# Layer norm spread over three engines, gate logits in column groups, and a new order of the first loads, in a one-core attention and mixture-of-experts kernel

## The chip, the cores and the metric

The kernel runs on one core of one Trainium2 chip. The metric is the device time of one execution in microseconds, the median of several runs. The core has TensorE (PE, with its weight loads as PEld), VectorE (DVE), ScalarE (ACT), GpSimd (POOL) and SyncE (SP), which here only issues DMA transfers.

## The reference

For x of shape (4, 1024, 256), with 16 heads of 16 and 8 experts of which each token takes 2:

```python
xn = _layernorm(x, axis=-1)
# attention
q, k, v = xn @ W_q.T, xn @ W_k.T, xn @ W_v.T          # per head, 16 heads of 16
attn = einsum('bihd,bjhd->bhij', q, k) * decay / 4     # decay: gamma_h ** (i - j), causal, no softmax
y = einsum('bhij,bjhd->bihd', attn, v)                 # normed per batch and head, then * gn_weight + gn_bias
attn_out = yn @ W_o.T
# experts
logits = xn @ gate_w.T + gate_b                        # 4096 x 8
probs = softmax(logits); the top 2 are kept as gates
h = relu(xn @ w1[e] + b1[e]); ye = h @ w2[e] + b2[e]
out = x + attn_out + sum over the 2 experts of gate * ye
```

## The kernel before

The 4096 tokens are 32 tiles of 128 (NT), tile n being tokens on the partitions and 256 features along them. The program is written engine by engine; the order on each engine is the order of the code, and semaphores tie the engines together. It has four stages.

The head. Eight groups of four tiles are loaded into `xn`. VectorE computes mean and variance of each tile (bn_stats, bn_aggr), ScalarE the root, VectorE the reciprocal and the normalised tiles into `x_grp`. TensorE transposes them (L633), ScalarE copies the transposed tiles out of PSUM (L446) and copies `x_grp` back into `xn` (L448). TensorE multiplies with the 8 gate columns (L641), ScalarE copies the 8x512 logits (L454), TensorE turns them back with four small transposes (L650) and VectorE adds the gate bias (L915). ScalarE and GpSimd also split the projection weights into a high and a low part (L467, L404).

Routing. On VectorE alone, a chain of some 45 dependent instructions finds each token's two experts and the row that each pair gets in `xs_rows`, a buffer in HBM sorted by expert. `rows_done` ends it. TensorE takes part with one pair of matmuls (L802), and does the first projections (L679, L692) and transposes of chunk 0 beside it.

Chunks. A loop over 32 chunks of 128 tokens computes the attention. For chunk i TensorE takes, in this order: query projection of i+1 (L692), key transposes of i+1 (L711), the state product of i (L741), the transposes of x of chunk i+2 (L670), query transposes of i+1 (L717), state sums (L764), the inner product (L753), scores of i+1 (L730), key and value projection of i+2 (L679). The scores of chunk 0 stand ahead of the loop and wait for `rows_done`. Beside the loop GpSimd scatters each token's two copies to `xs_rows`.

Experts. 39 slots of 256 rows (NS) go through two layers (L825, L623), and results are added by scatter to `sum_rows`, an HBM buffer that starts as a copy of x.

The sync engine issues nearly all transfers, all on one queue (q1 on the page). In the order of its program: x of group 0, constants, gate weights and bias, x of groups 1 to 7, group-norm constants, three projection weights; then x of chunks 0 and 1 into `x_chunk`, 39 stores of `spare_rows` that fill all of `xs_rows` (258 KB each, a loop at L309), the copy of x into `sum_rows` (L311, 4 MB inside HBM), and after `rows_done` three transfers each for the pairs of chunk 0 and 1 (`pair_chunk` of 256 KB, `pair_info` and `row_chunk` of 2 and 1 KB) and x of chunks 2 and 3 (128 KB each). The store loop waits for `spare`, which GpSimd gives once it has written the spare row numbers into `spare_rows` (L399).

Of the kernel before, what the change touches and what calls it, by code (L numbers as in the profile page):

```python
# [29 lines left out]
ALU = mybir.AluOpType  # L30
# [21 lines left out]
GRP = 4  # L52
NG = NT // GRP
# [64 lines left out]
def build(nc, where, x, wq_t, wkv_t, wo_t, gn, gate_t, gate_b, w1, w2, b1, b2, const, out):  # L118
# [9 lines left out]
    with ExitStack() as ctx:  # L128
# [35 lines left out]
        gate_w = sb("gate_w", [P, KC, E])  # L164
# [15 lines left out]
        w_raw = [ff(KC * cols) for cols in (D, 2 * D, D)]  # L180
        x_grp = ff(2, GRP, D)
        x_grp_t = ff(2, KC, GRP * P)
        logit_t = sb("logit_t", [E, 2, GRP * P])
# [3 lines left out]
        rstd = sb("rstd", [P, 2, GRP])  # L187

# [6 lines left out]
        after_route = ff.at  # L195

        ff.at = 0
# [5 lines left out]
        assert ff.at <= after_route  # L203
        ff.at = early
        s_f = ff(NB, HB * P)
        assert ff.at <= after_route
        ff.at = after_route
# [50 lines left out]
        for name in (  # L258
            "consts_in gn_in wq_in wkv_in wo_in small_in w_split_h w_split_l zeroed spare_rows_out "
            "x_in0 x_in1 x_in2 x_in3 x_in4 x_in5 x_in6 x_in7 "  # L260
            "ln_stats ln_var ln_std ln_rstd ln_xg ln_t_psum ln_t_sb ln_logit_psum ln_logit_t ln_back_psum ln_logit ln_xn "
# [14 lines left out]
        def _(sp):  # L276
# [4 lines left out]

            ln_load(0)
# [6 lines left out]
            for k, (src, name) in enumerate(((wq_t, "wq_in"), (wkv_t, "wkv_in"), (wo_t, "wo_in"))):  # L289
                sp.dma_start(w_raw[k].rearrange("p (k n) -> p k n", k=KC),  # L290
                             src.rearrange("(k p) n -> p k n", p=P)).then_inc(s[name], 16)
# [12 lines left out]
            sp.wait_ge(s["ln_xn"], 1)  # L304
# [11 lines left out]
            sp.wait_ge(s["ln_xn"], NG)  # L316
# [77 lines left out]
        def _(pool):  # L394
            nc.gpsimd.memset(spare_rows[:], 0.0).then_inc(s["zeroed"], 1)
# [5 lines left out]
            for n, dst in enumerate((wq, wkv, wo)):  # L401
                pool.wait_ge(s["w_split_h"], n + 1)
                flat = dst[:].rearrange("p s k n -> p s (k n)")
                nc.gpsimd.tensor_tensor(flat[:, 1], w_raw[n], flat[:, 0].bitcast(F32), ALU.subtract).then_inc(s["w_split_l"], 1)  # L404

# [30 lines left out]
        def _(act):  # L436
# [3 lines left out]

            def ln_copies(g, par):
# [5 lines left out]
                act.wait_ge(s["ln_xg"], g + 1)  # L447
                nc.scalar.activation(xn[:, bass.ds(g * GRP, GRP), :], x_grp[:, par], ACT.Copy).then_inc(s["ln_xn"], 1)  # L448

            def ln_logit_copy(g, par):  # L450
                act.wait_ge(s["ln_logit_psum"], g + 1)

                wait(act, s["ln_back_psum"], g - 1)
                nc.scalar.activation(logit_t[:, par], ps[0:E, 4 + par, :], ACT.Copy).then_inc(s["ln_logit_t"], 1)  # L454

            def step(g, par):
                if within(g + 1, NG):
                    ln_std(g + 1, 1 - par)
                if within(g, NG):
                    ln_copies(g, par)  # L460
                if within(g - 1, NG):
                    ln_logit_copy(g - 1, 1 - par)

            def proj_weight_high(n):
                dst, name = ((wq, "wq_in"), (wkv, "wkv_in"), (wo, "wo_in"))[n]
# [3 lines left out]
            for g in range(-1, NG + 1):  # L469
                step(g, g % 2)  # L470
                if g >= NG - 3 and g < NG:
                    proj_weight_high(g - (NG - 3))
# [143 lines left out]
        def _(pe):  # L616
            pe.wait_ge(s["consts_in"], 16)
# [644 lines left out]
```

## Time and profile before

| | |
|---|---|
| median of 3 runs | 773.83 us (773.81 to 775.23) |
| the profiled execution | 776.25 us |
| its span in the profile | 774.4 us |
| TensorE busy | 723.4 us, 93% of the span |
| VectorE, ScalarE, GpSimd busy | 76%, 65%, 36% |
| granted TensorE clock, mean | 0.971 of full |

The span is the time from the first to the last instruction in the profile; the profiled execution's own time is 1.85 us longer. The granted clock has two levels, 1.2 and 2.4 GHz (0.5 and 1.0 in the rows). A row of the timeline says when an instruction or a run of equal ones (xN) started and how long it took, and in brackets for how long its engine had been idle before and what released it.

### The profile page before, as it was taken

The numbers are of one execution on the slowest core, as the hardware profiler recorded it, in microseconds if no ns is written. First come the engines' busy times: TensorE is split into PE (matmuls) and PEld (weight loads), VectorE is DVE, ScalarE is ACT, GpSimd is POOL, SyncE is SP. The second block draws the span as 40 slices with busy tenths as digits, with TensorE's granted clock in tenths as the row PEclk, the third lists the DMA queues.
The fourth block names the chain that finished last, engine by engine and source line by source line (L and its number), as shares of the span: only waits on it lengthen the run. The fifth ranks groups of instructions, "written<-read, shape, count | busy, mean of one in ns | idle before, by whom it ended". The sixth has DMA issues, their size and how long they took to land.

```text
span 774.4 us, 20048 instructions
## 1 busy us (share of the span) xinstructions
PE 723.4 (93%) x6588; PEld 672.0 (87%) x6588; DVE 585.5 (76%) x1025; ACT 499.8 (65%) x881; POOL 278.5 (36%) x223
## 2 busy tenths in 40 slices
PE   2957999999999789999999999999999999999957
PEld 1426888888888689999999999999999999999957
DVE  5867788878888677778777787777778878778545
ACT  2842434443444666877878778788787787877780
POOL 0012533333332023443543534435345354353320
PEclk9987999999999798999999999999999999999989
DMA  8994443333335575888888988888888788886249
GB/s 287 364 354 154 147 122 102 109 123 109 102 109 195 237 227 147 216 254 200 242 243 204 258 227 222 253 193 247 231 219 256 210 236 242 207 250 171 34 117 332
DMA packets 89047, 157.85 MB, mean 204 GB/s; under 512 B 26496, under 2 KB 66560, under 8 KB 78976
## 3 DMA queue, kind: packets, MB, share of 16 engines
q1 hardware_dynamic: 74720, 138.87, 55.5%
q0 software_dynamic: 14304, 18.69, 14.9%
q8 instruction: 13, 0.21, 0.1%
q14 instruction: 10, 0.08, 0.0%
HBM read 111.67 MB, written 37.37 MB: 192 GB/s over the span
## 4 chain that ended last, share of the span: by engine, by line
PE 88%; DVE 5%; issue 3%; DMA 2%; ACT 1%; POOL 0%; SPq 0%; POOLq 0%; DVEq 0%; ACTq 0%
PE ps L825 29%; PE ps L623 27%; PE ps L679 7%; PE ps L730 5%; PE ps L753 4%; PE ps L692 3%; PE ps L703 2%; PE ps L877 2%; PE ps L741 2%; PE ps L764 2%; PE ps L641 2%; PE ps L717 1%; PE ps L711 1%; DMA xn<-x 1%; PE ps L670 1%
## 5 line engine op out<-in xcount | busy, mean ns | idle before, releaser
L825 PE MATMUL ps<-arena_r 128*128 128x256 f32 x1872 | 235.9, 287 | 4.7 <-DVE arena_r L1114 3.9
L825 PEld LDWEIGHTS ps<-arena_r 128*128 128x128 f32 x1872 | 232.2, 196 | 5.2 <-issue 5.2
L623 PE MATMUL ps<-arena_r 128*128 128x256 f32 x1872 | 233.8, 285 | 0.0
L623 PEld LDWEIGHTS ps<-arena_r 128*128 128x128 f32 x1872 | 226.8, 192 | 0.3 <-DVE arena_r L1155 0.3
L426 POOL TENSOR_TENSOR fence_out<-eps_col 128x1 f32<-128x1 f32 x39 | 78.7, 2017 | 281.8 <-DVE arena_f L1127 281.8
L480 ACT ACTIVATE arena_r<-arena_f 128x2048 fp32r<-128x2048 f32 x78 | 145.5, 1921 | 4.6 <-DMA arena_f<-w 4.6
L428 POOL DMA_INDIRECT sum_rows<-arena_f,pair_slot x78 | 124.3, 1594 | 18.1 <-issue 16.7
L562 ACT ACTIVATE arena_f<-ps,arena_f 128x256 f32<-128x256 f32 x156 | 64.8, 472 | 94.8 <-PE ps L825 71.7
L1143 DVE TENSOR_TENSOR arena_r<-arena_f,arena_r 128x2048 fp32r<-128x2048 f32 x39 | 89.4, 2292 | 34.6 <-ACT arena_r L480 34.6
L1155 DVE TENSOR_TENSOR arena_r<-arena_f,arena_r 128x512 fp32r<-128x512 f32 x78 | 55.6, 713 | 57.2 <-ACT arena_r L570 57.0
L1053 DVE TENSOR_TENSOR arena_f<-ps,cst 128x512 f32<-128x512 f32 x128 | 84.6, 683 | 17.9 <-PE ps L730 17.9
L1139 DVE TENSOR_TENSOR arena_r<-arena_f,arena_r 128x2048 fp32r<-128x2048 f32 x39 | 89.1, 2284 | 1.6 <-ACT arena_r L480 1.6
L414 POOL DMA_INDIRECT xs_rows<-pair_chunk,row_chunk x64 | 62.6, 978 | 20.4 <-issue 20.1
L496 ACT ACTIVATE arena_f<-ps 128x256 f32<-128x256 f32 x32 | 12.3, 384 | 86.3 <-DVE arena_f L1041 86.3
L562 ACT ACTIVATE pair_chunk<-ps,arena_f 128x256 f32<-128x256 f32 x156 | 65.6, 474 | 3.2
L1155 DVE TENSOR_TENSOR arena_r<-pair_chunk,arena_r 128x512 fp32r<-128x512 f32 x78 | 50.5, 689 | 13.5 <-ACT arena_r L570 13.5
L679 PE MATMUL ps<-wkv,arena_r 128*128 128x512 f32 x192 | 54.4, 420 | 1.0 <-DVE arena_r L1034 1.0
L679 PEld LDWEIGHTS ps<-wkv,arena_r 128*128 128x128 f32 x192 | 34.4, 193 | 17.6 <-issue 11.8
L570 ACT ACTIVATE arena_r<-arena_f 128x512 fp32r<-128x512 f32 x78 | 49.4, 633 | 0.0
L730 PE MATMUL ps<-arena_f 32*128 32x256 f32 x512 | 37.6, 409 | 9.1 <-DVE rows L1019 9.1
L412 POOL TENSOR_TENSOR fence_out<-eps_col 128x1 f32<-128x1 f32 x32 | 6.2, 193 | 109.6 <-DMA row_chunk<-rows 109.5
L570 ACT ACTIVATE arena_r<-pair_chunk 128x512 fp32r<-128x512 f32 x78 | 45.0, 633 | 0.0
(132 smaller groups left out, 823.6 us busy)
## 6 DMA issues: line engine op xcount, KB each, us to landing
arena_f<-w SPq DMA_DIRECT2D x78, 1024.0 KB, 6.6
xs_rows<-spare_rows SPq DMA_DIRECT2D x39, 258.0 KB, 4.1
arena_f<-xs_rows SPq DMA_DIRECT2D x39, 258.0 KB, 3.8
pair_chunk<-xn SPq DMA_DIRECT2D x32, 256.0 KB, 2.6
arena_f<-b SPq DMA_DIRECT2D x39, 128.0 KB, 4.2
xn<-x SPq DMA_DIRECT2D x8, 512.0 KB, 8.6
x_chunk<-xn SPq DMA_DIRECT2D x32, 128.0 KB
arena_f<-sum_rows SPq DMA_DIRECT2D x8, 512.0 KB, 7.6
```

What stands on the lines that cost most here:

```text
L426: nc.gpsimd.tensor_tensor(fence_out[:, 0:1], eps_col[:], eps_col[:], ALU.add).then_inc(s["fence"], 1)
L428: nc.gpsimd.indirect_dma_start(sum_rows, bass.IndirectOffsetOnAxis(ap=pair_slot[:, par, j:j + 1], axis=0), ys[:, j * D:(j + 1) * D], None, ...
L480: nc.scalar.activation(parts_[par][:, 0], raw[par], ACT.Copy).then_inc(s[f"w{k + 1}_h"], 1)
L562: last = nc.scalar.activation(h_f[hp][:, o * SLOT:(o + 1) * SLOT], ps[:, 2 + hp, o * SLOT:(o + 1) * SLOT], ACT.Relu, bias=b1_slot[:, par, ...
L570: nc.scalar.activation(h_r[:, 0, hp * 2 * SLOT:(hp + 1) * 2 * SLOT], h_f[hp], ACT.Copy).then_inc(s["h_h"], 1)
L623: last = pe.matmul(out_ap, lhs(a), rhs(b), start=start and n == 0, stop=stop and n == 2, **kw)
L679: last = pe.matmul(ps[:, 4, :], xt[:, par, a, k * P:(k + 1) * P], wkv[:, b, k, :], start=(m == 0 and k == 0), stop=(m == 2 and k == KC - 1))
L825: last = pe.matmul(ps[:, 2 + hp, o * SLOT:(o + 1) * SLOT], w1_r[par][:, a, at:at + P], xs_r[:, b, k * SLOT:(k + 1) * SLOT], start=(m == 0 ...
L1053: V.tensor_tensor(s_f[:, g].rearrange("p (h i) -> p h i", h=HB), ps[:, g, :].rearrange("p (h i) -> p h i", h=HB), C["causal"].unsqueeze(1) ...
L1139: V.tensor_tensor(w1_r[par][:, 1], w1_raw[par], w1_r[par][:, 0].bitcast(F32), ALU.subtract).then_inc(s["w1_l"], 1)
L1143: V.tensor_tensor(w2_r[par][:, 1], w2_raw[par], w2_r[par][:, 0].bitcast(F32), ALU.subtract).then_inc(s["w2_l"], 1)
L1155: V.tensor_tensor(h_r[:, 1, cols], h_f[hp], h_r[:, 0, cols].bitcast(F32), ALU.subtract).then_inc(s["h_l"], 1)
```

## The change

It does five things, all in the head.

1. Layer norm in place. Of a group's four tiles VectorE now normalises tile 0, ScalarE tile 1 (Identity with scale rstd and bias -mean*rstd, which VectorE computes in `ln_shift`), GpSimd tiles 2 and 3, each in `xn` itself. The buffer `x_grp` and the copy back are gone.
2. Gate logits in four column groups. The gate weights are padded with zeros to 32 columns; each tile of a group has a matmul of 128 columns of its own, whose result goes to 32 partitions of its own. One ScalarE copy of 128x128 takes them out.
3. The logits are turned back by one matmul against selected columns of the identity, for all four tiles, into a region of one PSUM bank; VectorE adds the bias once for all 32 tiles.
4. The loads are issued in another order: the identity apart from the other constants, weights between groups of x, gate bias, wo and the group-norm constants last.
5. The weight splits stand between the groups (after groups 2, 4 and 6), in the order wkv, wq, wo, and the spare row numbers are written behind GpSimd's tiles of group 3. `s_f` lies at another address.

```diff
@@ sync
             ln_load(0)
-            sp.dma_start(cst[:], const).then_inc(s["consts_in"], 16)
-            sp.dma_start(gate_w[:], gate_t.rearrange("(k p) e -> p k e", p=P)).then_inc(s["small_in"], 16)
+            sp.dma_start(cst[:, 0:P], const[:, 0:P]).then_inc(s["ident_in"], 16)
+            ln_load(1)
+            sp.wait_ge(s["gate_zero"], 1)
+            sp.dma_start(gate_w[:, :, 0:E], gate_t.rearrange("(k p) e -> p k e", p=P)).then_inc(s["small_in"], 16)
+            weights_in(0)
+            ln_load(2)
+            weights_in(1)
+            ln_load(3)
+            sp.dma_start(cst[:, P:], const[:, P:]).then_inc(s["consts_in"], 16)
+            for g in range(4, NG):
+                ln_load(g)
             sp.dma_start(gate_bias[:], gate_b.rearrange("(a e) -> a e", a=1).to_broadcast([P, E])).then_inc(s["small_in"], 16)
-            for g in range(1, NG):
-                ln_load(g)
+            weights_in(2)
             sp.dma_start(gn_sb[:], gn).then_inc(s["gn_in"], 16)
...
-            sp.wait_ge(s["ln_xn"], 1)
+            for name in ("ln_xn_v", "ln_xn_a", "ln_xn_p"):
+                sp.wait_ge(s[name], 1)
             tokens_stage(0, 0)
             tokens_stage(1, 1)
             sp.wait_ge(s["spare"], 1)
@@ gpsimd
-            pool.wait_ge(s["consts_in"], 16)
-            pool.wait_ge(s["zeroed"], 1)
-            nc.gpsimd.tensor_copy(spare_rows[:, :, D:D + 1], C["spare_no"].unsqueeze(2)).then_inc(s["spare"], 1)
...
+            def ln_norm(g, par):
+                pool.wait_ge(s["ln_rstd"], g + 1)
+                for t in (2, 3):
+                    last = nc.gpsimd.tensor_scalar(xn[:, g * GRP + t], xn[:, g * GRP + t], mean_var[:, par, t, 0:1], rstd[:, par, t:t + 1],
+                                                   ALU.subtract, ALU.mult)
+                last.then_inc(s["ln_xn_p"], 1)
...
+            for g in range(NG):
+                ln_norm(g, g % 2)
+                if g in (2, 4):
+                    proj_weight_low(g // 2 - 1)
+                if g == 3:
+                    pool.wait_ge(s["consts_in"], 16)
+                    pool.wait_ge(s["zeroed"], 1)
+                    nc.gpsimd.tensor_copy(spare_rows[:, :, D:D + 1], C["spare_no"].unsqueeze(2)).then_inc(s["spare"], 1)
+            proj_weight_low(2)
@@ scalar
+            def ln_norm(g, par):
+                act.wait_ge(s["ln_shift"], g + 1)
+                nc.scalar.activation(xn[:, g * GRP + 1], xn[:, g * GRP + 1], ACT.Identity,
+                                     scale=rstd[:, par, 1:2], bias=ln_shift[:, par, 1:2]).then_inc(s["ln_xn_a"], 1)
...
-                act.wait_ge(s["ln_xg"], g + 1)
-                nc.scalar.activation(xn[:, bass.ds(g * GRP, GRP), :], x_grp[:, par], ACT.Copy).then_inc(s["ln_xn"], 1)
...
+                if within(g, NG):
+                    ln_norm(g, par)
                 if within(g - 1, NG):
-                    ln_logit_copy(g - 1, 1 - par)
+                    ln_copies(g - 1, 1 - par)
+                if within(g - 2, NG):
+                    ln_logit_copy(g - 2, par)
@@ tensor
                 for k in range(KC):
-                    last = pe.matmul(ps[0:E, 4 + par, :], gate_w[:, k, :], x_grp_t[:, par, k, :], start=(k == 0), stop=(k == KC - 1))
+                    for t in range(GRP):
+                        last = pe.matmul(ps[t * EC:(t + 1) * EC, 6 + par, 0:P], gate_w[:, k, :], x_grp_t[:, par, k, t * P:(t + 1) * P],
+                                         start=(k == 0), stop=(k == KC - 1), skip_group_check=True)
...
-                for t in range(GRP):
-                    last = pe.transpose(ps[:, 6 + par, t * E:(t + 1) * E], logit_t[:, par, t * P:(t + 1) * P], ident[0:E, 0:E])
+                pe.matmul(ps[:, 5, g * GRP * E:(g + 1) * GRP * E], logit_t[:, par], ident.rearrange("p (t e) -> p t e", t=GRP)[:, :, 0:E],
+                          start=True, stop=True, skip_group_check=True).then_inc(s["ln_back_psum"], 1)
@@ vector
+                nc.vector.scalar_tensor_tensor(ln_shift[:, par], mean_var[:, par, :, 0], -1.0, rstd[:, par], ALU.mult, ALU.mult).then_inc(s["ln_shift"], 1)
+                nc.vector.tensor_scalar(xn[:, g * GRP], xn[:, g * GRP], mean_var[:, par, 0, 0:1], rstd[:, par, 0:1],
+                                        ALU.subtract, ALU.mult).then_inc(s["ln_xn_v"], 1)
...
+            dve.wait_ge(s["ln_back_psum"], NG)
+            nc.vector.tensor_tensor(logits[:], ps[:, 5, 0:NT * E].rearrange("p (t e) -> p t e", t=NT),
+                                    gate_bias[:].unsqueeze(1).to_broadcast([P, NT, E]), ALU.add).then_inc(s["ln_logit"], 1)
```

What this does to the lists of two engines. GpSimd's program ahead of the first scatter was this (the arena_f memset clears `v_pad`):

```order
L395 MEMSET spare_rows 128x516
L396 MEMSET arena_f 128x1024
L399 COPY spare_rows<-cst 128x2 [waits zeroed,consts_in]
L404 ISA
L404 TENSOR_TENSOR wq<-arena_f,wq 128x512 [waits w_split_h]
L404 TENSOR_TENSOR wkv<-arena_f,wkv 128x1024 [waits w_split_h]
```

and is now this, up to the copy that lets the stores of spare rows begin:

```order
L411 TENSOR_SCALAR xn<-xn,mean_var,rstd 128x256 [waits ln_rstd]
L411 TENSOR_SCALAR xn<-xn,mean_var,rstd 128x256
L418 TENSOR_TENSOR wkv<-arena_f,wkv 128x1024 [waits w_split_h]
L411 TENSOR_SCALAR xn<-xn,mean_var,rstd 128x256 [waits ln_rstd]
L411 TENSOR_SCALAR xn<-xn,mean_var,rstd 128x256
L427 COPY spare_rows<-cst 128x2 [waits zeroed,consts_in]
```

The copy into `spare_rows` has moved from the third place behind eight tiles of layer norm (groups 0 to 3; those of groups 2 and 3 are shown) and the split of wkv. ScalarE's program, on which that split waits, has in the new kernel at the same place:

```order
L463 ACTIVATE std<-mean_var,eps_col 128x4 [waits ln_var]
L467 ACTIVATE xn<-xn,ln_shift,rstd 128x256 [waits ln_shift]
L475 ACTIVATE arena_f<-ps 128x512 [waits ln_t_psum] x2
L481 ACTIVATE logit_t<-ps 128x128 [waits ln_logit_psum]
L496 ACTIVATE wkv<-arena_f 128x1024 [waits wkv_in]
```

The split of wkv there stands behind the root of group 3, the tile of group 2, the copies of group 1 and the logits of group 0; before, the splits began after group 5.

## Rows read from the trace of the kernel before

**Rows 1.** The page: span, and TensorE's granted clock in 40 slices.

```profile
span 774.4 us, 20048 instructions
PEclk9987999999999798999999999999999999999989
```

**Rows 2.** The timeline, VectorE and GpSimd: start, duration, engine, line, operation.

```profile
1.18 0.95 POOL L396 MEMSET arena_f<- 128x1024 f32 x1
...
9.99 1.41 DVE L894 BATCH_NORM_STATS2 stats<-xn 128x6 f32<-128x256 f32 x4 [4.06 <-DMA xn<-x]
...
44.40 0.19 DVE L915 TENSOR_TENSOR logits<-ps,gate_bias 128x32 f32<-128x32 f32 x1 [0.55 <-PE ps L650]
...
62.13 0.18 DVE L1019 CAST rows<-rs 128x32 int32<-128x32 f32 x1
```

**Rows 3.** The timeline, TensorE.

```profile
13.44 1.94 PE L633 MATMUL ps<-cst,arena_f 128*128 128x128 f32 x8 [13.44 <-DVE arena_f L908]
...
18.45 2.96 PE L641 MATMUL ps<-arena_f,gate_w 128*8 128x512 f32 x4
...
21.35 1.10 PE L633 MATMUL ps<-cst,arena_f 128*128 128x128 f32 x8
...
62.37 2.09 PE L730 MATMUL ps<-arena_f 32*128 32x256 f32 x16 [9.13 <-DVE rows L1019]
...
64.40 2.93 PE L679 MATMUL ps<-wkv,arena_r 128*128 128x512 f32 x6
...
69.09 0.38 PE L670 MATMUL ps<-cst,x_chunk 128*128 128x128 f32 x2
...
71.08 1.15 PE L730 MATMUL ps<-arena_f 32*128 32x256 f32 x16
...
72.16 1.66 PE L679 MATMUL ps<-wkv,arena_r 128*128 128x512 f32 x6
```

**Rows 4.** The timeline, the sync engine's issues.

```profile
18.49 30.18 SPq L309 DMA_DIRECT2D xs_rows<-spare_rows  x39
48.87 0.59 SPq L311 DMA_DIRECT2D sum_rows<-x  x1
...
62.35 0.70 SPq L299 DMA_DIRECT2D pair_chunk<-xn  x1
...
66.48 1.18 SPq L295 DMA_DIRECT2D x_chunk<-xn  x2
```

**Rows 5.** DMA: packets of 21-50, 51-63 us; last column issue to landing.

```profile
DMA packets 5692, 10.32 MB, mean 356 GB/s; under 512 B 637, under 2 KB 767, under 8 KB 5690
...
DMA packets 51, 3.28 MB, mean 274 GB/s; under 512 B 0, under 2 KB 0, under 8 KB 0
...
xn<-x SPq DMA_DIRECT2D x1, 512.0 KB, 3.4
...
gn_sb<-gn SPq DMA_DIRECT2D x1, 2.0 KB, 7.4
...
xs_rows<-spare_rows SPq DMA_DIRECT2D x1, 258.0 KB, 4.2
...
sum_rows<-x SPq DMA_DIRECT2D x1, 16.2
```

**Rows 6.** Groups by form, 0-80 us: shapes, count, busy us, mean ns.

```profile
L908 DVE TENSOR_SCALAR arena_f<-xn,mean_var,rstd 128x256 f32<-128x256 f32 x32 | 11.8, 430 | 0.3
L894 DVE BATCH_NORM_STATS2 stats<-xn 128x6 f32<-128x256 f32 x32 | 11.2, 412 | 7.2 <-DMA xn<-x 7.2
...
L448 ACT ACTIVATE xn<-arena_f 128x1024 f32<-128x1024 f32 x8 | 8.4, 1052 | 0.0
...
L404 POOL TENSOR_TENSOR wkv<-arena_f,wkv 128x1024 fp32r<-128x1024 f32 x1 | 2.4, 2355 | 2.6 <-ACT wkv L467 2.6
...
L467 ACT ACTIVATE wkv<-arena_f 128x1024 fp32r<-128x1024 f32 x1 | 1.0, 1038 | 0.0
```

**Rows 7.** One line, L908: ns least, median, most.

```profile
L908 DVE TENSOR_SCALAR arena_f<-xn,mean_var,rstd x32: 402/409/1070, 11.9 to 37.6; 128x256 f32<-128x256 f32 x32
```

**Rows 8.** Stretches of 2 us (then PEclk, DMA share, GB/s), and a TensorE restart.

```profile
68.00:70.00 2.00, 2.00 (x17) 1.95 (x16) 1.41 (x3) 0.86 (x3) 1.70 (x2) 0.89 0.42 146
...
266.00:268.00 2.00, 2.00 (x17) 2.00 (x16) 1.03 (x2) 1.37 (x4) 0.00 (x0) 0.89 0.97 410
...
261.03 8.37 PE L825 MATMUL ps<-arena_r 128*128 128x256 f32 x48 [3.88 <-DVE arena_r L1114]
```

More of the change, by code:

```diff
@@ L52 @@
 GRP = 4
+EC = P // GRP
 NG = NT // GRP
@@ L202, in build @@
         early = 2 * KC * F + 2 * SJ * W + 2 * (FC + D + SJ)
-        assert ff.at <= after_route
-        ff.at = early
+        ff.at = max(early, head_end)
         s_f = ff(NB, HB * P)
-        assert ff.at <= after_route
-        ff.at = after_route
+        after_route = ff.at
         kq_f = ff(2, 2 * D)
@@ L315, in _ @@
             pairs_stage(1, 1)
-            sp.wait_ge(s["ln_xn"], NG)
+            for name in ("ln_xn_v", "ln_xn_a", "ln_xn_p"):
+                sp.wait_ge(s[name], NG)
             sp.wait_ge(s["xt_psum"], 1)
@@ L459, in step @@
                 if within(g, NG):
-                    ln_copies(g, par)
+                    ln_norm(g, par)
                 if within(g - 1, NG):
-                    ln_logit_copy(g - 1, 1 - par)
+                    ln_copies(g - 1, 1 - par)
+                if within(g - 2, NG):
+                    ln_logit_copy(g - 2, par)
             def proj_weight_high(n):
-                dst, name = ((wq, "wq_in"), (wkv, "wkv_in"), (wo, "wo_in"))[n]
+                dst, name = ((wkv, "wkv_in"), (wq, "wq_in"), (wo, "wo_in"))[n]
                 act.wait_ge(s[name], 16)
                 nc.scalar.activation(dst[:].rearrange("p s k n -> p s (k n)")[:, 0], w_raw[n], ACT.Copy).then_inc(s["w_split_h"], 1)
[L469 to L472, printed above, removed]
+            for g in range(-1, NG + 2):
+                ln_step(g, g % 2)
+                if g in (2, 4, 6):
+                    proj_weight_high(g // 2 - 1)
             def w_high(k, sl, par):
@@ L627, in ln_transposes @@
             def ln_transposes(g, par):
-                pe.wait_ge(s["ln_xg"], g + 1)
+                for name in ("ln_xn_v", "ln_xn_a", "ln_xn_p"):
+                    pe.wait_ge(s[name], g + 1)
                 wait(pe, s["ln_t_sb"], KC * (g - 1))
@@ L895, in ln_stats @@
                 dve.wait_ge(s["ln_stats"], GRP * (g + 1))
+                wait(dve, s["ln_xn_p"], g - 1)
                 for t in range(GRP):
@@ L901, in ln_norm @@
                 dve.wait_ge(s["ln_std"], g + 1)
+                wait(dve, s["ln_xn_p"], g - 1)
+                wait(dve, s["ln_xn_a"], g - 1)
                 nc.vector.reciprocal(rstd[:, par], std[:, par]).then_inc(s["ln_rstd"], 1)
                 dve.wait_ge(s["ln_rstd"], g + 1)
-                wait(dve, s["ln_t_psum"], KC * (g - 1))
-                wait(dve, s["ln_xn"], g - 1)
-                for t in range(GRP):
-                    last = nc.vector.tensor_scalar(x_grp[:, par, t], xn[:, g * GRP + t], mean_var[:, par, t, 0:1], rstd[:, par, t:t + 1],
-                                                   ALU.subtract, ALU.mult)
-                last.then_inc(s["ln_xg"], 1)
-            def ln_logit(g, par):
-                dve.wait_ge(s["small_in"], 32)
-                dve.wait_ge(s["ln_back_psum"], g + 1)
-                nc.vector.tensor_tensor(logits[:, bass.ds(g * GRP, GRP), :], ps[:, 6 + par, 0:GRP * E].rearrange("p (t e) -> p t e", t=GRP),
-                                        gate_bias[:].unsqueeze(1).to_broadcast([P, GRP, E]), ALU.add).then_inc(s["ln_logit"], 1)
+                nc.vector.scalar_tensor_tensor(ln_shift[:, par], mean_var[:, par, :, 0], -1.0, rstd[:, par], ALU.mult, ALU.mult).then_inc(s["ln_shift"], 1)
+                nc.vector.tensor_scalar(xn[:, g * GRP], xn[:, g * GRP], mean_var[:, par, 0, 0:1], rstd[:, par, 0:1],
+                                        ALU.subtract, ALU.mult).then_inc(s["ln_xn_v"], 1)
             def ln_step(g, par):
@@ L922, in ln_step @@
                     ln_norm(g, par)
-                if within(g - 3, NG):
-                    ln_logit(g - 3, 1 - par)
-            for g in range(-1, NG + 3):
+            for g in range(-1, NG):
                 ln_step(g, g % 2)
+            dve.wait_ge(s["small_in"], 32)
+            dve.wait_ge(s["ln_back_psum"], NG)
+            nc.vector.tensor_tensor(logits[:], ps[:, 5, 0:NT * E].rearrange("p (t e) -> p t e", t=NT),
+                                    gate_bias[:].unsqueeze(1).to_broadcast([P, NT, E]), ALU.add).then_inc(s["ln_logit"], 1)
             dve.wait_ge(s["consts_in"], 16)
```

47 lines of the change are left out of this document (23 added, 24 removed).

## The prediction

> **What bounds the kernel now.** I read the page first: the span is 774.4 us and TensorE's granted clock is full except in a few slices [rows 1]. The chain that ended last is nearly all TensorE after the first 62 us, so what counts is when TensorE gets into its steady work, and at what clock. The change touches only the stage before that, the head. The timeline of the head says how it ends today: VectorE adds the last logits at 44.40, the routing arithmetic runs on VectorE to 62.31 (the row cast at 62.13 takes 0.18), and TensorE starts the scores of chunk 0 at 62.37, waiting for nothing else [rows 2, 3]. So it looks as if every microsecond taken from the layer norm came off the end.
>
> The DMA queue says otherwise. SP sends all its transfers down one queue. After the loads it issues 39 stores of spare rows from 18.49 to 48.67, then the 4 MB copy of x into the sums at 48.87, and only then the transfers of chunk 0 and 1 at 62.35 and x of chunk 2 at 66.48 [rows 4]. From 21 to 50 us 10.3 MB move at 356 GB/s, and from 51 to 63 us not one packet under 8 KB is counted: the engines carry nothing but the 4 MB copy, which lands 16.2 us after its issue, at 65.1 [rows 5]. A small transfer issued behind others waits for them: 2 KB of norm constants took 7.4 us, when the very first 512 KB took 3.4 [rows 5]. So the queue is full from the first load to 65.1, and is free less than 3 us after the routing is. VectorE and the queue are two chains of nearly one length, and the change shortens only the first.
>
> **The change part by part.**
>
> Layer norm on three engines. Per group VectorE now does four statistics (0.41 each), four aggregates, and four normalisations of 0.43; ScalarE copies the result back in 1.05 [rows 6]. After it, VectorE does one normalisation and a four-column product (about 0.2), ScalarE one 128x256 activation (about 0.4, half of what it copied), GpSimd two. VectorE's own work per group falls from about 3.4 to 2.6 us. GpSimd's tensor_scalar isn't in the trace: 128x1024 memset takes 0.95 and a two-input subtraction 2.36 [rows 2, 6], so a quarter of each bounds it at 0.25 and 0.65 (with its fixed part); I take 0.5. It starts on the same reciprocal as VectorE's. One of VectorE's normalisations took 1.07 instead of 0.41 when it met the subtraction of wq on GpSimd [rows 7], so per group I add 0.4 for meetings.
>
> Logits in column groups. Two 512-column products per group become eight of 128 columns and 32 rows, the same columns in all. The trace has 2.96 us for one group at the slow early pace [rows 3]; if the four groups of 32 columns don't overlap it stays 2.96, if they overlap fully it is under 1. The way back is one matmul in place of four; both are short. The Trainium skill (TensorE: Matmul & The Clock Gate, Measured speedup vs the span model) gives three column groups 2.38 times the speed; by it the sum below would have about 1.2 in this place, by the row 2.96, and no run here shows which. I use both ends.
>
> Loads. Bytes are the same; the order puts x of groups 1 to 3 ahead of most constants. Before, group 1 came at 9.97. At 356 GB/s, 64 KB of identity and 512 KB of x bring group 1 about 1.6 us behind group 0, at 5.8; gate weights, wkv and x of group 2 bring that to 9.7, x of group 3 to 11.9. Together VectorE reaches its last normalisation near 31, and the logits stand near 36 (34 to 38) in place of 44.6. The routing keeps its 17.9 us, so the rows are ready at about 54. Alone that would give 8.6 us.
>
> The spare stores. They carry the loss. Their start now hangs on a longer chain, as GpSimd's list shows: the copy of the spare numbers stands behind four normalisations and the low split of wkv. Worked out: x of group 2 lands at 9.7, statistics and reciprocal to 11.75, GpSimd normalises group 1 to 13.0, TensorE transposes it at its slow early pace in 1.94 (1.10 later) [rows 3] to 14.9, logits of group 0 to 15.9 or 17.9. ScalarE has by then its copies to 16.7, then the logit copy to 17.0 or 18.2, the high split of wkv (1.04) to 18.1 or 19.3. GpSimd's low split (2.36 [rows 6]) ends at 20.5 to 21.7, the normalisation of group 3 at 21.6 to 23.1, the copy 0.2 later: first store issued at 21.8 to 23.3, I take 22.5. Before it was 18.49, with about 1.5 us of queue ahead of it (it landed after 4.2 [rows 5]; a 258 KB transfer alone is worth 2.7 by the 3.4 of the first 512 KB). So the queue would run dry at about 20.0 and stand empty for some 2.4 us, with bounds 0 and 3.5. The stores and the 4 MB copy keep their lengths, since the queue is full in both: the copy lands at 65.1 + 2.4 = 67.5.
>
> Behind the copy. SP has the rows at 54 and is free of the stores at about 52, so it issues the transfers of chunks 0 and 1 and x of chunk 2 by 58. They wait in the queue, 640 KB in three transfers and four of 1 or 2 KB in tiny pieces. At 356 GB/s the bytes take 1.8; the tiny pieces take between nothing and about 2.5, half the 4.1 us in which SP issues them today; I take 1.5. x of chunk 2 arrives at 70.8.
> TensorE, from 54, does scores, projections and the state product of chunk 0, as before in 6.6 us (62.37 to 69.0 [rows 3]), and stands before the transposes of chunk 2 from about 60.5 to 70.8. All of chunk 0 behind it in program order waits too. Before, these transposes ran at 69.0. Loss so far 1.8, where 8.6 were to be gained.
>
> The clock. In the old run TensorE started cold at 62.37 and had its full clock in the slice from 68 to 70 (0.89 mean), so its cold stretch, 6.1 us, lay ahead of the transposes of chunk 2 [rows 3, 8]. In the new run it stands still ten microseconds and starts cold again at 70.8. After the later standstill it resumed at 261.03 and went up in 266 to 268, about 5.4 us later [rows 8]. In a cold stretch the scores take 2.09 against 1.15 and the projection 2.93 against 1.66 in rows where TensorE has no gap [rows 3], so 5.4 to 6.1 us cold lose half of themselves: 2.9, bounds 1.5 (some of the stretch falls on waits) and 3.5. Before, this loss was there as well, but on work that is now hidden in the wait.
>
> Sum: +1.8 + 2.9 = +4.7 us. What follows is TensorE's unchanged steady work and shifts as a whole. The profiled execution took 776.25 for a span of 774.4, so it would show a span near 779; against the median of the runs, 773.83, the forecast is 778.5.
> Moving s_f to other addresses, the merged bias addition (one of 0.4 for eight of 0.19) and the later gate bias and wo loads cost nothing: they lie under the routing or under the queue.
>
> **The rivals.**
> A, forecast: the queue empties 1 to 3.5 us and TensorE restarts cold; +2.5 to +7.5. Chance 0.60.
> B, the stores start in time (GpSimd near its lower bound, column groups overlapping, or the splits earlier), so the copy lands at 65.1 again, x of chunk 2 at 67 to 68.4, and the cold stretch costs 1.5 to 2.9: between -0.6 and +3.3, say +1.5, 775.3. For it: 1.5 us of queue stand ahead of the stores. Against: four normalisations and a 2.36 split stand before the trigger, and ScalarE's split in turn behind TensorE. Chance 0.16, half of it inside the noise.
> C, faster: the small transfers do not wait for the 4 MB copy, but share the engines with it. Then x of chunk 2 is there by 60.5, TensorE doesn't stand still, and the head's whole gain of 8.6 arrives: 765.2. It decides if x of chunk 2 lands before about 66. For it: the old run never had a small transfer issued well inside the copy. Against: norm constants at 7.4 us, and that no small packet moved between 51 and 63. The Trainium skill (DMA: Bandwidth & Descriptors, Queues, rings and completion order) says that an engine consumes one ring's descriptors in order and alternates only between rings; here all are SP's, which is against C; the 7.4 agrees. Chance 0.12.
> D, GpSimd and VectorE meet so often (each blocked as in [rows 7], 1.07 for 0.41) that a group's normalisation costs GpSimd 2.5 instead of 1.2: the first store then starts 5 us later than I have it, near 27.5, and the time is +9.7, 783.5. Chance 0.12.
>
> **How the numbers follow.** A measurement of this kernel tells about 0.2%, 1.5 us, from no change. Faster: C and a sliver of B, 0.14. Same: half of B, 0.09. Slower: A, the rest of B, and D, 0.77. A's own range is 776.3 to 781.3. For 8 in 10 I take in B down to 774.5 and the near part of D up to 782.5.
>
> **What would show it.** In the new profile: last logits at 34 to 38; the first spare store after 21; DMA share falling for some 2 us around 21 to 23; the copy landing at 66 to 69; TensorE idle about 10 us before the transposes of x_chunk with a DMA or "issue" as releaser, and a clock of 0.5 for 5 to 6 us behind it. The forecast is wrong if x of chunk 2 lands while the copy is still running, if the spare stores start before 20.5, or if the clock stays up through the wait.

## The result, and the profile after

| | before | after |
|---|---|---|
| median | 773.85 us (6 runs, 773.47 to 775.23) | 783.25 us (6 runs, 781.72 to 784.39) |
| ratio | 1 | 1.0118 (95% interval 1.0103 to 1.0133) |
| the profiled execution | 776.25 us, span 774.4 | 783.21 us, span 781.4 |

The changed kernel is 1.2% slower. The forecast was slower by 4.7 us, with 774.5 to 782.5 as its range: the direction was right, the size was half of what came, and the range missed by 0.8 us.

The sync engine's issues in the timeline of the changed kernel, which answer to [rows 4]. (The two rows of stores come from two answers that overlap by one store: there are 39 in all.)

```profile
15.55 1.22 SPq L302 DMA_DIRECT2D x_chunk<-xn  x2
...
24.73 15.40 SPq L317 DMA_DIRECT2D xs_rows<-spare_rows  x20
...
39.80 15.39 SPq L317 DMA_DIRECT2D xs_rows<-spare_rows  x20
...
55.39 0.59 SPq L319 DMA_DIRECT2D sum_rows<-x  x1
...
59.71 0.70 SPq L306 DMA_DIRECT2D pair_chunk<-xn  x1
...
63.20 5.14 SPq L308 DMA_DIRECT2D row_chunk<-rows  x1
...
68.52 1.28 SPq L302 DMA_DIRECT2D x_chunk<-xn  x2
```

The first store goes out at 24.73 instead of 18.49, and the 4 MB copy at 55.39 instead of 48.87. The engine then issues five of the small transfers at 0.6 to 0.7 us each, and sits in the sixth for 5.14 us while the copy is under way. X of chunk 2 is only issued at 68.52. Three answers on the DMA queue answer to [rows 5]: the changed kernel from 20.5 to 26 us, the old one in the same stretch, and the changed kernel's copy:

```profile
DMA packets 113, 0.17 MB, mean 31 GB/s; under 512 B 15, under 2 KB 44, under 8 KB 113
...
DMA packets 1232, 2.05 MB, mean 373 GB/s; under 512 B 131, under 2 KB 351, under 8 KB 1231
...
sum_rows<-x SPq DMA_DIRECT2D x1, 15.8
```

The queue runs empty near 21.3 us and moves data again only near 25.6: 31 GB/s over the stretch, which had carried 373. The copy lands at 55.39 + 15.8 = 71.2 instead of 65.1. TensorE's rows in the timeline, against [rows 3]; the last one is the old kernel's, its transposes for chunk 3:

```profile
59.74 2.09 PE L760 MATMUL ps<-arena_f 32*128 32x256 f32 x16 [9.20 <-DVE rows L1046]
...
73.48 0.69 PE L700 MATMUL ps<-cst,x_chunk 128*128 128x128 f32 x2 [7.09 <-DMA x_chunk<-xn]
...
77.25 1.96 PE L760 MATMUL ps<-arena_f 32*128 32x256 f32 x16
...
82.03 0.38 PE L700 MATMUL ps<-cst,x_chunk 128*128 128x128 f32 x2
...
75.05 0.38 PE L670 MATMUL ps<-cst,x_chunk 128*128 128x128 f32 x2
```

The scores of chunk 0 start 2.6 us earlier than before (59.74 against 62.37), and then the transposes of chunk 2 wait 7.1 us for their DMA and run at 73.48, 4.4 later than before. Behind them TensorE is slow: from these transposes to those of chunk 3 it takes 8.55 us, where the old kernel took 6.0 (69.09 to 75.05). The granted clock, in stretches of 2 us (the last three columns are clock, DMA share, GB/s):

```profile
66.00:68.00 2.00, 0.39 (x4) 0.20 (x2) 0.78 (x2) 0.36 (x1) 0.00 (x0) 1.00 1.47 524
...
70.00:72.00 2.00, 0.00 (x0) 0.00 (x0) 0.00 (x0) 0.00 (x0) 0.00 (x0) 0.50 1.01 289
...
76.00:78.00 2.00, 2.00 (x36) 1.48 (x30) 0.69 (x2) 0.62 (x2) 1.54 (x3) 0.50 0.31 109
78.00:80.00 2.00, 2.00 (x20) 1.27 (x13) 0.77 (x2) 0.04 (x1) 0.48 (x1) 0.76 0.67 220
```

It was up at 66 to 68, fell in the standstill, and came back in the stretch 78 to 80, about 5.5 us after the restart. So 4.4 us of lateness and 2.6 us of slow clock make the 7.0 us between the two spans; from the transposes of chunk 3 to the end both traces take the same 699.4 us.

Why were the stores so late? GpSimd in the same timeline:

```profile
9.05 2.56 POOL L411 TENSOR_SCALAR xn<-xn,mean_var,rstd 128x256 f32<-128x256 f32 x2 [6.85 <-DVE rstd L937]
...
19.56 2.38 POOL L418 TENSOR_TENSOR wkv<-arena_f,wkv 128x1024 fp32r<-128x1024 f32 x1 [1.27 <-ACT wkv L496]
...
21.91 2.43 POOL L411 TENSOR_SCALAR xn<-xn,mean_var,rstd 128x256 f32<-128x256 f32 x2
24.28 0.20 POOL L427 COPY spare_rows<-cst 128x2 f32<-128x2 f32 x1
```

and one line each of GpSimd's and VectorE's normalisations (ns least, median, most), which answer to [rows 7]:

```profile
L411 POOL TENSOR_SCALAR xn<-xn,mean_var,rstd x16: 1209/1217/1350, 9.1 to 36.6; 128x256 f32<-128x256 f32 x16
...
L940 DVE TENSOR_SCALAR xn<-xn,mean_var,rstd x8: 405/406/411, 9.1 to 33.5; 128x256 f32<-128x256 f32 x8
```

A tile costs GpSimd 1.22 us, three times what it costs VectorE, and two stand in each group. In the chain that ended last GpSimd's tiles are the largest item of the head (40% between 9 and 46 us), and the logits that stood at 44.59 come at 41.93 instead of the 36 of the forecast:

```profile
15.74 2.55 POOL xn L411 x2
18.29 1.23 issue
19.56 2.38 POOL wkv L418
21.94 2.41 POOL xn L411 x2
...
32.84 4.96 POOL xn L411 x4
...
41.51 0.42 DVE logits L954
```

### The profile page after: what moved, and what is told of

It is laid out like the page before. It is cut to its first block, busy times and chain, and to the rows that moved or that the text cites. A ratio compares the mean times of both kernels' runs of the same rounds, so it can differ in the third digit from the quotient of the medians.

```text
span 781.4 us, 20206 instructions
## 1 busy us (share of the span) xinstructions
PE 716.9 (92%) x6668; PEld 675.3 (86%) x6668; DVE 576.8 (74%) x1002; ACT 495.3 (63%) x881; POOL 297.4 (38%) x240
## 4 chain that ended last, share of the span: by engine, by line
PE 85%; DVE 4%; issue 3%; POOL 3%; DMA 3%; SPq 1%; ACT 1%; POOLq 0%; DVEq 0%; ACTq 0%
PE ps L855 29%; PE ps L651 27%; PE ps L709 6%; PE ps L760 4%; PE ps L783 4%; PE ps L722 3%; PE ps L733 2%; PE ps L907 2%; POOL xn L411 2%; PE ps L794 2%; PE ps L771 2%; PE ps L747 1%; PE ps L741 1%; DMA xn<-x 1%; PE ps L700 1%
## 5 line engine op out<-in xcount | busy, mean ns | idle before, releaser
L452 POOL DMA_INDIRECT sum_rows<-arena_f,pair_slot x78 | 123.4, 1582 | 18.1 <-issue 17.6
```

The source lines that it names most:

```text
L452: nc.gpsimd.indirect_dma_start(sum_rows, bass.IndirectOffsetOnAxis(ap=pair_slot[:, par, j:j + 1], axis=0), ys[:, j * D:(j + 1) * D], None, ...
```

## The experiments

All ratios are to runs of the kernel before that were taken beside them on the same chip; its median there was 774.7 to 775.4 us. Theory 1 is that of the forecast: the DMA queue, made late by the stores of spare rows, holds up x of chunk 2, and the standstill costs TensorE its clock besides. Theory 2 is that something else in the new head costs the time.

| kernel | median us | ratio (95% interval) | span, profiled |
|---|---|---|---|
| before_stores_late | 782.45 | 1.0092 (1.0079 to 1.0105) | 781.3 |
| stores_early | 772.90 | 0.9969 (0.9956 to 0.9982) | 769.6 |
| copy_in_pieces | 772.81 | 0.9969 (0.9955 to 0.9983) | 772.7 |
| before_pieces | 775.60 | 1.0001 (0.9990 to 1.0012) | 774.0 |
| kept_busy | 780.62 | 1.0075 (1.0060 to 1.0090) | 779.5 |
| gpsimd_one_tile | 781.32 | 1.0085 (1.0069 to 1.0102) | 778.6 |
| copy_on_scalar_queue | 784.27 | 1.0115 (1.0095 to 1.0134) | 783.2 |
| early_one_tile | 774.32 | 0.9988 (0.9975 to 1.0001) | 772.3 |
| all_three | 765.29 | 0.9879 (0.9860 to 0.9897) | 763.2 |
| gpsimd_none | 764.55 | 0.9871 (0.9851 to 0.9891) | 762.2 |
| before_new_loads | 772.27 | 0.9960 (0.9949 to 0.9972) | 771.8 |

**Before, with late stores.** One wait is added to the old kernel, and nothing of the change is in it.

```diff
             sp.wait_ge(s["spare"], 1)
+            sp.wait_ge(s["ln_xn"], 3)
             with sp.Fori(0, NS) as sl:
```

> The kernel before, with one wait added: the sync engine starts the stores only once the third group of layer norm is done (near 24.2 us instead of 18.5). Nothing else of the change is in it. Theory 1: the copy lands near 71, x of chunk 2 near 73.3, TensorE stands still from 69 to 73.3, and if that is enough to lose its clock a cold stretch of 2 to 3 us comes on top: 778 to 781. Theory 2: 774.

It took 782.45 us, 1.0092, nearly the changed kernel's loss. Sync engine and TensorE in its timeline:

```profile
24.77 30.11 SPq L310 DMA_DIRECT2D xs_rows<-spare_rows  x39
55.09 0.59 SPq L312 DMA_DIRECT2D sum_rows<-x  x1
...
62.64 2.09 PE L731 MATMUL ps<-arena_f 32*128 32x256 f32 x16 [9.08 <-DVE rows L1020]
...
73.45 0.69 PE L671 MATMUL ps<-cst,x_chunk 128*128 128x128 f32 x2 [5.18 <-DMA x_chunk<-xn]
...
82.25 0.38 PE L671 MATMUL ps<-cst,x_chunk 128*128 128x128 f32 x2
```

The stores start within 0.1 us of those of the changed kernel, and so do the transposes of chunk 2 (73.45 against 73.48), although the routing here ended 2.9 us later. The end of the routing no longer matters; the queue alone sets the time. After 5.2 us of standstill TensorE restarts cold here too (8.8 us to the next chunk's transposes). The time is 1.5 us beyond the 778 to 781 expected. The lateness isn't the reason: the copy landed at 71.2 and the transposes ran at 73.45, as expected (71 and 73.3). The old kernel's median was 774.9 in these runs, 1.1 above the 773.85 of the first ones, and the cold stretch cost 2.8, near its upper end.

**Stores early.** In the changed kernel the two columns of row numbers come by their own small DMA, and GpSimd writes them ahead of its first tile.

```diff
+            sp.dma_start(spare_no[:], const[:, sa:sz]).then_inc(s["spare_in"], 16)
             ln_load(1)
...
+            pool.wait_ge(s["spare_in"], 16)
+            pool.wait_ge(s["zeroed"], 1)
+            nc.gpsimd.tensor_copy(spare_rows[:, :, D:D + 1], spare_no[:].unsqueeze(2)).then_inc(s["spare"], 1)
...
-                if g == 3:
-                    pool.wait_ge(s["consts_in"], 16)
-                    pool.wait_ge(s["zeroed"], 1)
-                    nc.gpsimd.tensor_copy(spare_rows[:, :, D:D + 1], C["spare_no"].unsqueeze(2)).then_inc(s["spare"], 1)
```

> The changed kernel with one thing undone: the two columns of spare row numbers come by a transfer of their own and GpSimd writes them before its first tile, so the sync engine can start the 39 stores as soon as it has issued x of chunks 0 and 1, near 16.8 us instead of 24.7. If the late stores are the cause (theory 1), the 4 MB copy lands near 65 instead of 71.2, the transposes of chunk 2 stand at about 67.5 instead of 73.5, TensorE hardly stands still, and the time is about 775 (783.2 less 6 for the start and 2 to 2.5 for the cold stretch). If the loss comes from elsewhere in the head (theory 2: GpSimd's tiles of 1.2 us, meetings on the ports, the order of the loads), it stays above 780.

772.90 us, 2 us under the 775 expected: the whole loss is gone with this, and 0.3% gained on the old kernel. The copy landed 16.1 us after its issue, at 63.6 and not near 65, and the transposes of chunk 2 ran at 66.04, not near 67.5, with no wait:

```profile
17.20 30.07 SPq L320 DMA_DIRECT2D xs_rows<-spare_rows  x39
47.49 0.58 SPq L322 DMA_DIRECT2D sum_rows<-x  x1
...
59.84 2.09 PE L762 MATMUL ps<-arena_f 32*128 32x256 f32 x16 [9.54 <-DVE rows L1048]
...
66.04 0.44 PE L702 MATMUL ps<-cst,x_chunk 128*128 128x128 f32 x2
```

The rest of the new head is in this kernel unchanged (the last logits come at 41.73), so theory 2 falls. The span of 769.6 flatters this kernel: its profiled execution was 1.5 us under its median.

**The copy in pieces.** The stores stay late; the copy is cut in 32.

```diff
-            sp.dma_start(sum_rows[0:NT * P].rearrange("(p t) d -> p (t d)", p=P),
-                         x.rearrange("b (q t) d -> (b q) (t d)", t=NT)).then_inc(s["sums_x"], 16)
...
                     pairs_stage(i + 2, par)
+                sums_part(i)
...
-                pool.wait_ge(s["sums_x"], 16)
+                pool.wait_ge(s["sums_x"], 16 * NT)
```

> The changed kernel, but the 4 MB copy of x into the sums is issued as 32 pieces of 128 KB, one in each chunk step, behind that step's pair transfers. The stores stay late. Theory 1 (small transfers wait in one queue behind the copy): nothing is left ahead of x of chunk 2 but the stores, which land near 58, so the transposes of chunk 2 run at about 66.4, right behind the work before them, with the cold stretch ahead of them as in the old kernel: 771 to 774. Theory 2 (the head is at fault): 781 or more.

772.81 us, as expected. The stores are as late as before, and nothing waits for x of chunk 2:

```profile
24.37 31.11 SPq L317 DMA_DIRECT2D xs_rows<-spare_rows  x39
...
67.73 0.38 PE L706 MATMUL ps<-cst,x_chunk 128*128 128x128 f32 x2
```

Taking away either link, the late start or the block behind it, recovers the whole. The same cut in the old kernel:

> The kernel before with only one thing changed: the 4 MB copy in 32 pieces inside the chunk loop. Its x of chunk 2 lands just before TensorE wants it, at 69, and nothing waits. If the queue was hidden there, as the forecast said, the time stays within 0.2% of 774.7, and what the copy cost in the changed kernel came only with the change. If the copy already held something up before, it gains 1 us or more.

Its ratio is 1.0001: in the old kernel the copy was hidden, and its price came with the change. An estimate from the 2.3 us between the copy's landing and the use of x in the changed kernel: in the old one x of chunk 2 was there near 67.4, 1.7 us before its transposes.

**Kept busy.** Sixty transposes of the identity ahead of the wait for x of chunk 2.

```diff
-                pe.wait_ge(s[f"xc{par}"], (n - par) * 8 + 16)
+                if not (isinstance(n, int) and n == 2):
+                    pe.wait_ge(s[f"xc{par}"], (n - par) * 8 + 16)
...
+                if isinstance(n, int) and n == 2:
+                    for _ in range(WARM):
+                        pe.transpose(ps[:, 4, 0:P], ident, ident)
+                    pe.wait_ge(s["xc0"], 32)
```

> The changed kernel, with 60 transposes of the identity into a free bank ahead of the wait for x of chunk 2, about 7 us of work whose result is overwritten. The stall stays as long; only TensorE's clock should stay up. If the cold restart is a term of its own, the time falls by 2 to 3 us, to about 780.7, and the granted clock reads 1.0 behind the wait. If it is none (the work behind the wait is held up by the other engines anyway), the time stays at 783.

780.62 us, as expected. In its timeline:

```profile
65.14 6.71 PE L703 MATMUL ps<-cst 128*128 128x128 f32 x60
74.15 0.44 PE L706 MATMUL ps<-cst,x_chunk 128*128 128x128 f32 x2 [2.29 <-DMA x_chunk<-xn]
...
80.17 0.38 PE L706 MATMUL ps<-cst,x_chunk 128*128 128x128 f32 x2
```

The granted clock read 1.00 from 64 to 82 us. X came 0.7 us later than in the changed kernel, and still the transposes of chunk 3 ran 1.9 us earlier. From one chunk's transposes to the next it is 6.0 us instead of 8.55: the cold restart costs 2.5 us, a term of its own, where the forecast had 2.9. Against the same 6.0 us it cost 2.8 in before_stores_late, 2.7 in gpsimd_one_tile, 1.8 in early_one_tile and 1.5 in copy_on_scalar_queue.

**One GpSimd tile.** VectorE takes tiles 0 and 2, GpSimd only tile 3.

```diff
-                for t in (2, 3):
+                for t in (3,):
...
+                for t in (2, 0):
+                    last = nc.vector.tensor_scalar(xn[:, g * GRP + t], xn[:, g * GRP + t], mean_var[:, par, t, 0:1], rstd[:, par, t:t + 1],
+                                                   ALU.subtract, ALU.mult)
```

> The changed kernel with GpSimd normalising one tile of each group instead of two and VectorE two instead of one. GpSimd's tile takes 1.22 us in the profile. Theory 1a (the stores are late because GpSimd's tiles stand ahead of the row numbers at 1.2 us each, where the forecast had 0.5): the first store goes out near 21.2 instead of 24.7, the copy lands near 67.7, x of chunk 2 is transposed near 70, still behind a standstill and with a cold clock: 778 to 781. Theory 1b (ScalarE's and TensorE's steps set the trigger, not GpSimd's tiles): less than 1 us gained.

The first store went out at 21.60, 3.1 earlier, the transposes of chunk 2 ran at 70.75, 2.7 earlier, and the span fell by 2.8. The median, 781.32, is just over the 778 to 781 expected, the profiled execution (780.43) within. The head became 6.3 us shorter (logits at 35.21), and that brought nothing: the 2.7 us come from the copy, which landed at 68.5 instead of 71.2, and the rest went into a longer standstill, 10.5 us instead of 7.1:

```profile
70.75 0.69 PE L700 MATMUL ps<-cst,x_chunk 128*128 128x128 f32 x2 [10.50 <-DMA x_chunk<-xn]
```

**Early stores and one tile, with the copy whole.**

> The changed kernel with stores early and one GpSimd tile per group, but the 4 MB copy whole and where it was: the kernel with all three, without the pieces. The head ends near 35.3 and the rows are ready near 53.3, but the copy, issued at about 46.5, lands only near 62.5 and x of chunk 2 near 65. Theory 1: TensorE, ready at 59.7, stands still for 5 us and restarts cold, so 6 us and more of head bring nothing against the kernel with stores early alone (772.9): 771 to 774. If the queue were not the bound: 766 to 768.

774.32 us, 0.3 beyond the 771 to 774 of theory 1 and far from the 766 to 768 of a queue that isn't the bound. The scores start 6.2 us before those of stores_early, and the kernel is no faster (ratio 0.9988 against 0.9969): the copy, issued at 46.28, lands at 64.4, and TensorE stands still for 7.3 us and restarts cold.

```profile
66.61 0.69 PE L702 MATMUL ps<-cst,x_chunk 128*128 128x128 f32 x2 [7.31 <-DMA x_chunk<-xn]
```

The copy took 18.1 us here, against 15.6 to 16.2 elsewhere, and why stays open. This is the forecast's mechanism without any late store; a shorter head alone brings it on.

**All three.** Early stores, the copy in pieces, one GpSimd tile.

> The changed kernel with stores early, the 4 MB copy in 32 pieces inside the chunk loop, and one GpSimd tile per group instead of two. With the queue out of the way the head's length should come off the end: the last logits near 36 instead of 41.9, rows ready near 54; but the stores, issued from 17 to 47, leave the queue free by 50. Expected 774.9 less 8: 766 to 768. If the head's gain is still lost somewhere: 771 or more.

765.29 us, 0.7 under the 766 to 768 expected. Now the head counts: scores at 53.41, transposes of chunk 2 at 59.67, no wait, span 763.2. Without GpSimd in the layer norm at all (VectorE tiles 0 and 2, ScalarE 1 and 3):

> As the kernel with all three, but GpSimd normalises nothing: VectorE two tiles, ScalarE two. VectorE needs about 3.0 us per group, ScalarE about 2.8. Last logits near 32 to 34 if GpSimd's 1.2 us tile was still in the way, 764 to 766; near 36 and 767 if VectorE sets the pace.

764.55 us, the lowest median of all, 1.3% below the old kernel. The last logits came at 34.14, 1.2 us before those of all_three (35.31), but with four runs each the two times overlap (763.84 to 765.32 and 765.09 to 765.45). No run parts what the column groups give to the head from what the layer norm gives.

**The copy on another queue.** Issued by ScalarE on its own queue, right before the small transfers.

```diff
+            act.wait_ge(s["rows_done"], 1)
+            nc.scalar.dma_start(sum_rows[0:NT * P].rearrange("(p t) d -> p (t d)", p=P),
+                                x.rearrange("b (q t) d -> (b q) (t d)", t=NT)).then_inc(s["sums_x"], 16)
             chunk(-1, 1)
```

> The changed kernel, but the 4 MB copy is issued by ScalarE on its own queue, once the first of the routing's rows is done (near 58.7), just ahead of the small transfers of SP. If small transfers wait because they stand in the same ring, x of chunk 2 lands in time, near 66, and the time is 772 to 775. If they wait because the 16 engines are busy with 64 KB pieces of 3 us, each of SP's packets meets one, x of chunk 2 lands at 73 or later, and the time is 783 or more.

784.27 us, the second case by its time, but the time alone doesn't decide it. The wait for the rows also holds up the work that ScalarE does for chunk 0, so that the scores start at 63.49 instead of 59.74, and the copy is issued 4.5 us later than in the changed kernel. What decides is the trace. Issues of both queues, the packets of 61 to 72 us (q10 is ScalarE's queue, q1 that of SP: packets, MB, share of 16 engines), and TensorE:

```profile
59.89 0.60 ACTq L571 DMA_DIRECT2D sum_rows<-x  x1
...
64.56 6.92 SPq L308 DMA_DIRECT2D row_chunk<-rows  x1
71.66 4.28 SPq L302 DMA_DIRECT2D x_chunk<-xn  x2
...
q10 hardware_dynamic: 64, 4.19, 110.8%
q1 hardware_dynamic: 32, 0.03, 0.8%
...
77.56 0.69 PE L701 MATMUL ps<-cst,x_chunk 128*128 128x128 f32 x2 [8.25 <-DMA x_chunk<-xn]
```

The copy landed 15.6 us after its issue, at 75.5, and x of chunk 2 was again used 2 us behind it, though it stood in another queue; SP was even stopped in its issues as before. While the 64 packets of 64 KB of the copy went through, 32 packets of SP's queue did, 0.03 MB of the 0.5 MB that were waiting there. So the small transfers were held up although they had a queue of their own, and the 16 engines that both queues share, busy with large packets, are what the trace leaves as the reason. The Trainium skill (DMA: Bandwidth & Descriptors, Issuing engines are not separate DMA queues) says that transfers run on the same 16 engines and interleave, whichever engine started them. The run agrees: one queue's packets did go in between the other's, 32 beside 64. What helped in the other runs is smaller pieces, or an earlier copy.

**The new load order alone**, in the old kernel, where the gate bias gets a semaphore of its own.

> The kernel before with only the new order of the loads (identity alone first, wkv and wq between groups, gate bias, wo and norm constants last; its layer norm and logits as before). Group 1 lands near 7 instead of 10 and the head ends 2 to 3 us earlier, near 42; the stores start as before, at 16 to 18, since nothing of GpSimd's stands ahead of them, and the copy lands near 65. Theory 1: x of chunk 2 near 67.5 is then what TensorE waits for, a wait of a microsecond or so: 773 to 775, gain of 0 to 2. If the loads' order were part of the loss: above 776.

772.27 us, a gain of 0.4% and a little more than expected: stores at 17.67, scores at 60.51, transposes of chunk 2 at 67.10. The wait of a microsecond that was expected is absent, since the copy landed at 63.3 and not near 65. This part of the change is good by itself.

**Before, once more.**

> The kernel before, unchanged, for a second profile: the first profiled execution took 776.25, 2.4 over its median of 773.85, while that of the changed kernel (783.21) lay on its median. Expected: an execution near 773.9, whose trace shows where the 2.4 us lie: in the cold stretch of TensorE at 62 to 68 us, or elsewhere.

It took 775.68 us, not the 773.9 expected, with a span of 773.8 and the same cold stretch (the clock up in the stretch 68 to 70). So the 2.4 us by which the first profiled execution (776.25) lay above its median are not in that stretch. The later executions of the old kernel spread from 773.1 to 777.6, and their mean granted clock goes with it: the 30 with 0.974 or more have a median of 774.5 us, the 42 below that 775.7. Both traces of the old kernel are of the second kind. The first six executions, with a median of 773.85, lie low in the spread: against the later medians of 774.7 to 775.4 the change costs about 8 us, against 7.0 between the two traces. What makes the last microsecond stays open.

## Why the prediction missed

**The two chains** (VectorE and the queue, of nearly one length) were read rightly: before_pieces gives 1.0001, and before_stores_late 0.92% of loss, of the change's 1.18%, without the change.

**The spare stores** are where it failed. The step reads "GpSimd's tensor_scalar isn't in the trace ... a quarter of each bounds it at 0.25 and 0.65 ...; I take 0.5". It is 1.22, outside both bounds. Neither row bounds it. A memset reads nothing and the subtraction is one operation, while this instruction does two (subtract, multiply) with two operands per partition; which of these makes it dear, no run shows. The trigger's chain holds four such tiles (groups 1 and 3): they took 2.55 and 2.43 us where the sum had some 1.25 each time, so 2.5 too cheap. X of group 2 came at 10.54, 0.8 late, and the logits took 1.08, the cheap end. Together the first store came at 24.73, not 22.5 (21.8 to 23.3), 2.2 late.

The copy was later still, at 71.2 and not 67.5, by 3.7 us. The other 1.5 come from a second term of the same step, the 1.5 us of queue ahead of the first store. The sum took it off the lateness of the stores (22.5 - 18.49 = 4.0 became 2.4). The times from issue to landing of the stores (least, median, most) show that this credit wasn't there when it counted. Old kernel from 18 to 22 and from 44 to 49 us, changed kernel from 24 to 28 and from 50 to 56:

```profile
DMA to landing us min/median/max: 4.2/4.4/4.5
...
DMA to landing us min/median/max: 2.8/3.1/4.2
...
DMA to landing us min/median/max: 2.2/2.4/2.7
...
DMA to landing us min/median/max: 3.0/3.1/4.1
```

The old kernel's queue had worked off what stood ahead by the time that the copy was issued, since from the first store to the issue of the copy SP takes 30.4 us there and 30.7 in the changed kernel. So the copy moves with the first store, one for one: 46.6 us from the first store's issue to the copy's landing before, 46.5 in the changed kernel, 46.4 in before_stores_late, 46.9 in gpsimd_one_tile (45.5 to 47.9 over all kernels with the copy whole in SP's queue).

**D** came within 0.3 us of the median (783.5) by luck. It had GpSimd right at 2.5 per group, but from meetings, and it put the first store near 27.5. VectorE's normalisations took 405 to 411 ns beside GpSimd's, where the one that met the two-input subtraction before took 1070 [rows 7]. GpSimd's pair took 2.55 when it started with VectorE's tile and 2.43 when it ran alone, so of the 0.4 us allowed for meetings 0.1 occurred. Meetings with the subtraction are real and can be dearer: in gpsimd_one_tile one of VectorE's normalisations took 2522 ns beside the subtraction of wkv.

**Behind the copy** the wait was over-priced. X of chunk 2 is used 2.1 to 2.3 us after the copy lands in each run that waits for it (71.2 to 73.48, 71.2 to 73.45, 68.5 to 70.75, 64.4 to 66.6, 71.8 to 74.15, 75.5 to 77.56), where the sum had 3.3. That gave back 1.0. (Of the 1.5 for tiny pieces the forecast says that it lies between nothing and 2.5, half of 4.1; half of 4.1 is 2.05.) It also assumed that SP would have issued everything by 58; SP was stopped from 63.20 to 68.34; before_stores_late, where its longest stop is 1.84 us, uses x of chunk 2 just as late.

**The clock** term, 2.9, measured 2.5 (kept_busy), and its place was right.

In the sum: 1.8 became 4.5 (2.2 more for the first store, 1.5 for the queue ahead, 1.0 less behind the copy), 2.9 became 2.5, and 4.7 became 7.0 in the traces. With 7.0 on the old median the time would have been 780.9, inside the range; the medians show 9.4 against the first runs of the old kernel and about 8 against the later ones, and that part of the miss no term explains.

**The head.** Last logits came at 41.9, not 34 to 38: the same mis-sized tile (with GpSimd out of the layer norm they come at 34.1). As the length of the head it cost nothing in this kernel, since TensorE waited for the queue, but in all_three and gpsimd_none it is what the head's gain depends on.

**Logits in column groups** did what the range's better end said. A group takes 1.08 us at the slow pace where it took 2.96 [rows 3], 2.7 times faster:

```profile
17.11 1.08 PE L673 MATMUL ps<-arena_f,gate_w 128*32 128x128 f32 x16
```

The Trainium skill (TensorE: Matmul & The Clock Gate, Measured speedup vs the span model) gives 2.38 for three groups of 512 columns; four of 128 columns gave 2.7 here, so the trace agrees that column groups overlap for the most part. The trigger hung on it: ScalarE had stood idle for 0.45 us when these logits ended, and its split of wkv was done at 19.48, just over the forecast's 18.1 to 19.3.

**C** is excluded: x of chunk 2 was used behind the landing of the whole copy in every run that has one, also where the copy had another queue.

## What to carry to other kernels

Before shortening a chain of work, ask of the DMA queue when it is free for the first transfer behind that chain, and in which order work triggers its long transfers: here the copy of two columns, 0.2 us of GpSimd, moved behind eight tiles and a split, its transfers started 6 us later, and that cost the kernel 1%. What stands in a queue at the start of a long series of transfers is no reserve for the transfer at its end. A large transfer that nothing needs soon belongs in pieces inside a later loop, not whole in front of small urgent ones, and moving it to another queue didn't help here. Price an instruction that the trace doesn't show by one with the same number of operations and operands, or keep the range open upward.

## What the runs showed of the hardware that was not expected

- GpSimd's tensor_scalar with two operations takes 1.21 to 1.35 us for 128x256 in f32, as much as its two-input subtraction of 128x512 (1.29). A normalisation on VectorE takes no longer beside it (405 to 411 ns), but 2522 ns beside the subtraction of 128x1024.
- ScalarE's Identity with a scale and a bias per partition took 0.60 us for 128x256, where its plain copies of that size from PSUM took 0.38.
- SyncE stood in the middle of its issues while the 4 MB copy was under way, for 5.1 us in one DMA, also where the copy was in ScalarE's queue (6.9 us in one, 4.3 in the next two).
- With the copy's 64 KB packets in one queue and small ones waiting in another, 32 small packets went through beside 64 large ones, and none beside them where both were in one queue (62 to 65 us: 16 packets, all large).
- TensorE restarted at half clock (0.50) after standstills of 5.2 to 10.5 us; in kept_busy, with 6.7 us of transposes and 2.3 us of waiting behind them, it stayed at 1.00.
